# Attention in a fused transformer block: V kept in SBUF, the causal mask of the maxima on VectorE, P times V in one block per unit

### What is the reference?

```python
q, k, v = x @ wq.T, x @ wk.T, x @ wv.T           # each (B, H=16, S=1024, Dh=16)
scores = einsum('bhqd,bhkd->bhqk', q, k) / sqrt(16)
scores = where(tril(ones((S, S))), scores, -inf)
out = einsum('bhqk,bhkd->bhqd', softmax(scores), v) @ wo.T
```

### What was edited?

V stays in SBUF for all batches (`keep["v"]`, float32), written by ScalarE in the projection. The tile with ones is filled by GpSimd in attention: a copy for each group, three groups ahead. The loads of the first two groups are issued, then the first rows of maxima, then the loads of the other two groups. A diagonal maxima block is no longer masked by a product; VectorE adds the mask (float32, 128 x 512, zeros ahead of the diagonal part) and reduces in one instruction. The eight products with V of a unit are issued together, after the third step of the next unit.

```diff
-                        nc.scalar.activation(va[n][:, :, 0:DH], ps[:, V + n, 0:D].rearrange("p (h d) -> p h d", h=H),
-                                             ACT.Copy).then_inc(s["v_ready"], 1)
+                        nc.scalar.activation(keep["v"][:, bass.ds(pb, 1), pu * NB + n, :].rearrange("p a c -> p (a c)"),
+                                             ps[:, V + n, 0:D], ACT.Copy).then_inc(s["v_ready"], 1)
...
-                sp.dma_start(vs[g][:], dram["v"][bass.ds(b, 1), g].rearrange("a p k c -> (a p) k c")).then_inc(m_loaded[g], 16)
...
-            for g in range(NG):
+            for g in range(2):
                 load(g, 0)
             store_maxima(0, FIRST_TURN // MXB + 1)
+            for g in range(2, NG):
+                load(g, 0)
...
-                on_diagonal = k0 + n == (qt + 1) * P
-                ins = nc.tensor.matmul(ps[:, MX + v, 0:n], qs[g][0:PRODUCTS * DH, head, qt * P:(qt + 1) * P],
-                                       ks[g][0:PRODUCTS * DH, head, k0:k0 + n], start=True, stop=not on_diagonal)
-                if on_diagonal:
-                    ins = nc.tensor.matmul(ps[:, MX + v, n - P:n], keep["identb"][:], keep["mask"][:], start=False, stop=True)
-                ins.then_inc(s_done[v], 1)
+                nc.tensor.matmul(ps[:, MX + v, 0:n], qs[g][0:PRODUCTS * DH, head, qt * P:(qt + 1) * P],
+                                 ks[g][0:PRODUCTS * DH, head, k0:k0 + n], start=True, stop=True).then_inc(s_done[v], 1)
...
+                for kt, col in keys:
+                    q0, n = queries(qb, kt)
+                    for head in range(HPG):
+                        ins = nc.tensor.matmul(ps[32 * head:32 * head + 32, O, q0 - qb * BLK:BLK],
+                                               vs[g][:, kt, head], prob[s % 2][:, head, col:col + n],
+                                               start=kt == 0, stop=kt == (qb + 1) * NB - 1, skip_group_check=True)
+                ins.then_inc(pv_done[s % 2], 1)
...
-                if s and head % 2:
-                    weigh(i, g, s - 1, head // 2)
+                if s and head == WEIGH:
+                    weigh(i, g, s - 1)
...
+                    if s == DIAG[0] and (g == 0 or not isinstance(b, int)):
+                        pl.wait_ge(pv_done[1], FREE + NU // 2 * i)
+                        take_v((g - 1) % G, b if g == 0 else b + 1)
+
+            def take_v(g, b):
+
+                hold(pl, held)
+                nc.gpsimd.tensor_copy(vs[g][:, :, :, 0:DH], keep["v"][:, bass.ds(b, 1), :, g * HPG * DH:(g + 1) * HPG * DH].rearrange(
+                    "p a k (h d) -> p (a k) h d", h=HPG)).then_inc(vs_ready, 1)
...
-                nc.vector.tensor_reduce(out, ps[:, MX + v, 0:n], AX.X, ALU.max, negate=True).then_inc(s_used[v], 1)
+                if k0 + n == (qt + 1) * P:
+                    hold(dve, held)
+                    nc.vector.tensor_tensor_reduce(masked[v][:, 0:n], ps[:, MX + v, 0:n], keep["mask"][:, BLK - n:], -1.0, -MASKED,
+                                                   ALU.add, ALU.min, out).then_inc(s_used[v], 1)
+                else:
+                    nc.vector.tensor_reduce(out, ps[:, MX + v, 0:n], AX.X, ALU.max, negate=True).then_inc(s_used[v], 1)
```

More of the change, by code:

```diff
@@ L128, in modulation @@
         loads = [(wmod, dram["wmod"]), (keep["wq"], dram["wq"]), (keep["wk"], dram["wk"]), (keep["wv"], dram["wv"])]
-        FILLS = 13
+        FILLS = 11
         @block.sync
@@ L146, in _ @@
             nc.gpsimd.memset(keep["ident"][:], 0.0).then_inc(filled, 1)
-            nc.gpsimd.memset(keep["identb"][:], 0.0).then_inc(filled, 1)
             nc.gpsimd.memset(keep["mask"][:], 0.0).then_inc(filled, 1)
@@ L150, in _ @@
             nc.gpsimd.memset(keep["ones"][:], 1.0).then_inc(filled, 1)
[L151 to L156, removed]
+            pl.wait_ge(filled, 5)
+            nc.gpsimd.affine_select(out=keep["ident"][:], in_=keep["ident"][:], pattern=[[-1, P]], compare_op=ALU.not_equal,
+                                    fill=1.0, base=0, channel_multiplier=1).then_inc(filled, 1)
+            nc.gpsimd.affine_select(out=keep["mask"][:, BLK - P:], in_=keep["mask"][:, BLK - P:], pattern=[[-1, P]], compare_op=ALU.is_ge,
                                     fill=MASKED, base=0, channel_multiplier=1).then_inc(filled, 1)
@@ L228, in project @@
         rest = [pool.sb(f"rest{n}", [P, BLK], F32) for n in range(4)]
-        va = [pool.sb(f"va{n}", [P, H, 2 * DH], F32) for n in range(NB)]
         shift = pool.sb("shift", [P, 2, KC], F32)
@@ L237, in project @@
         names = ("stats_ready", "mv_ready", "var_ready", "std_ready", "rstd_ready", "xhat_ready", "xt_done", "shift_ready", "ht_ready",
-                 "qk_done", "high_ready", "rest_ready", "mid_ready", "low_ready", "v_done", "v_ready", "ones_ready", "held",
+                 "qk_done", "high_ready", "rest_ready", "mid_ready", "low_ready", "v_done", "v_ready", "held",
                  "rows_done", "rows_copied", "gate_step", "rows_ready", "rows_stored")
         s = {n: pool.sem(n) for n in names}
-        x_loaded, qk_stored, v_stored = pool.sems("x_loaded"), pool.sems("qk_stored", 4), pool.sems("v_stored", NB)
+        x_loaded, qk_stored = pool.sems("x_loaded"), pool.sems("qk_stored", 4)
         block = ctx.enter_context(nc.Block())
@@ L264, in step @@
                         sp.dma_start(dst.rearrange("a t h d s -> (a h d) t s"), parts[n][:]).then_inc(qk_stored[n], 16)
[L265 to L268, removed]
             for u in range(2):
@@ L278, in _ @@
                 sp.wait_ge(qk_stored[n], 16 * 2 * B)
-            for n in range(NB):
-                sp.wait_ge(v_stored[n], 16 * 2 * B)
         @block.tensor
@@ L364, in step @@
                     take_mid(3)
+                    pb, pu = b - 1 + u, 1 - u
                     for n in range(NB):
                         act.wait_ge(s["v_done"], 4 * (j - 1) + n + 1)
-                        if not early:
-                            act.wait_ge(v_stored[n], 16 * (j - 1))
-                        nc.scalar.activation(va[n][:, :, 0:DH], ps[:, V + n, 0:D].rearrange("p (h d) -> p h d", h=H),
-                                             ACT.Copy).then_inc(s["v_ready"], 1)
+                        nc.scalar.activation(keep["v"][:, bass.ds(pb, 1), pu * NB + n, :].rearrange("p a c -> p (a c)"),
+                                             ps[:, V + n, 0:D], ACT.Copy).then_inc(s["v_ready"], 1)
             deviation(0)
-            act.wait_ge(s["ones_ready"], NB)
             blocks(act, step)
@@ L385, in step @@
                         nc.gpsimd.tensor_tensor(low[n], rest[n][:], mid[n], ALU.subtract).then_inc(s["low_ready"], 1)
-            for n in range(NB):
-                nc.gpsimd.memset(va[n][:, :, DH:], 1.0).then_inc(s["ones_ready"], 1)
             blocks(pl, step)
@@ L473, in attend @@
         ks = [pool.sb(f"ks{u}", [P, HPG, S], BF16) for u in range(NG)]
-        vs = [pool.sb(f"vs{u}", [P, KT, P], F32) for u in range(NG)]
+        vs = [pool.sb(f"vs{u}", [P, KT, HPG, 2 * DH], F32) for u in range(NG)]
         prob = [pool.sb(f"prob{w}", [P, HPG, 2 * BANK], F32) for w in range(2)]
@@ L480, in attend @@
         out_sb = [pool.sb(f"out_sb{w}", [P, BLK], F32) for w in range(2)]
+        masked = [pool.sb(f"masked{v}", [P, BLK], BF16) for v in range(3)]
         ps = pool.ps()
@@ L488, in attend @@
         pv_done, o_used, o_stored = pool.sems("pv_done"), pool.sem("o_used"), pool.sems("o_stored")
-        ones_ready, held = pool.sem("ones_ready"), pool.sem("held")
+        ones_ready, vs_ready, held = pool.sem("ones_ready"), pool.sem("vs_ready"), pool.sem("held")
         block = ctx.enter_context(nc.Block())
@@ L497, in attend @@
         LOADS, OUTS = 2 * PRODUCTS, HPG + 1
-        FREE = 1
+        FREE, WEIGH = 1, 2
         assert NM * HPG == 2 * STEPS and NU % 2 == 0 and (STEPS - AHEAD) * 2 == NM
@@ L606, in maxima_rows, with weigh @@
                                     keep["ident"][:]).then_inc(s_done[TB], 1)
-            def weigh(i, g, s, half):
+            def weigh(i, g, s):
                 qb, keys = UNITS[s]
[L611 to L625, removed]
+                for v in range(2):
+                    pe.wait_ge(exp_done[v], FREE + i * (STEPS // 2) + HPG * (s + 1) // 2)
+                if s in DIAG:
+                    pe.wait_ge(cut_done, i * HPG * len(DIAG) + HPG * (DIAG.index(s) + 1))
+                if keys[0][0] == 0:
+                    pe.wait_ge(o_used, FREE + 2 * i + qb)
+                    pe.wait_ge(vs_ready, NG + i + 1)
+                for kt, col in keys:
[5 more added lines that the diff above has]
+                ins.then_inc(pv_done[s % 2], 1)
             def step(b, g, c, nxt, more):
@@ L632, in step @@
                 if c == 0:
-                    pe.wait_ge(m_loaded[g], 48 * (b + 1))
+                    pe.wait_ge(m_loaded[g], 32 * (b + 1))
                 if c == AHEAD and more:
@@ L661, in body @@
```

(19 more changed lines are left out.)

### What did one profiled run look like?

One profiled execution on the slowest core, in us unless ns is written; L12 is line 12 of the kernel. 1 busy time (PEld: TensorE's weight loads), 2 busy tenths in 40 slices (PEclk: granted clock), 3 DMA queues, 4 the chain that ended last, 5 costly groups with the idle time before them and its releaser, 6 DMA issues. The chain is left out here.

```text
span 1238.2 us, 23450 instructions
## 1 busy us (share of the span) xinstructions
PE 1051.5 (85%) x6538; PEld 643.7 (52%) x6539; DVE 799.8 (65%) x1955; ACT 540.9 (44%) x866; POOL 458.4 (37%) x569
## 2 busy tenths in 40 slices
PE   4998469998999899999993677830899999999995
PEld 2555124343344334444421455630688888888885
DVE  3664468886788778888821588778655555555553
ACT  1565006665566666666681122224433333333331
POOL 1344402221122112222222178773255555555554
PEclk8999559999999999999996777555899999999998
DMA  4687980444444444444003657642244444444443
GB/s 153 218 274 248 150 131 7 80 83 80 75 78 81 80 77 78 82 80 79 11 15 112 208 206 250 235 152 79 39 80 81 80 81 81 80 81 81 77 83 54
DMA packets 103393, 133.09 MB, mean 107 GB/s; under 512 B 13993, under 2 KB 77614, under 8 KB 102162
## 3 DMA queue, kind: packets, MB, share of 16 engines
q1 hardware_dynamic: 86610, 105.01, 35.7%
q0 software_dynamic: 16704, 27.08, 12.0%
HBM read 82.79 MB, written 48.99 MB: 106 GB/s over the span
## 5 line engine op out<-in xcount | busy, mean ns | idle before, releaser
L687 ACT ACTIVATE att_prob<-att_ps 128x384 f32<-128x384 f32 (+2 forms) x384 | 298.7, 812 | 217.9 <-PE att_ps L645 217.7
L745 DVE TENSOR_REDUCE att_negmax<-att_ps 128x1 f32<-128x512 f32 (+3 forms) x512 | 293.2, 587 | 113.8 <-PE att_ps L595 68.3
L595 PE MATMUL att_ps<-att_ks,att_qs 96*128 96x512 bf16 (+3 forms) x768 | 257.8, 348 | 47.7 <-DMA att_ks<-k_parts 21.8
L726 POOL TENSOR_SCALAR_AFFINE_SELECT att_prob<-att_prob 128x256 f32<-128x256 f32 x256 | 103.9, 406 | 412.6 <-ACT att_prob L687 412.3
L645 PE MATMUL att_ps<-att_qs,att_ks 98*128 98x512 bf16 (+3 forms) x768 | 244.5, 330 | 1.8 <-ACT att_prob L687 1.3
L595 PEld LDWEIGHTS att_ps<-att_ks,att_qs 96*128 96x128 bf16 x768 | 76.3, 99 | 226.3 <-issue 117.2
L621 PE MATMUL att_ps<-att_prob,att_vs 128*32 128x512 f32 (+3 forms) x1536 | 165.2, 503 | 1.8 <-POOL att_prob L726 1.7
L1374 POOL DMA_INDIRECT exp_gb<-batch_gates,exp_batch x71 | 69.6, 980 | 171.3 <-DVE exp_y L1391 98.8
L1365 POOL DMA_INDIRECT out<-exp_y,exp_token x71 | 112.9, 1590 | 28.3 <-issue 21.1
L745 DVE TENSOR_REDUCE att_negmax_far<-att_ps 128x1 f32<-128x128 f32 (+3 forms) x256 | 122.8, 480 | 0.1
L1285 PE MATMUL exp_ps<-wuh,exp_xth 128*128 x284 | 119.7, 422 | 1.1 <-DVE exp_xtl L1396 1.1
(11 more groups left out here) (168 smaller groups left out, 1562.8 us busy)
## 6 DMA issues: line engine op xcount, KB each, us to landing
att_qs<-q_parts SPq DMA_DIRECT2D x96, 128.0 KB, 4.6
att_ks<-k_parts SPq DMA_DIRECT2D x96, 128.0 KB, 7.5
exp_x<-x_by_expert SPq DMA_DIRECT2D x71, 129.0 KB, 2.1
v_tiles<-prj_va SPq DMA_DIRECT2D x32, 256.0 KB, 3.5
att_vs<-v_tiles SPq DMA_DIRECT2D x16, 512.0 KB, 9.4
wu<-in_wu SPq DMA_DIRECT2D x8, 1024.0 KB, 7.0
q_parts<-prj_parts SPq DMA_DIRECT2D x16, 384.0 KB, 2.6
k_parts<-prj_parts SPq DMA_DIRECT2D x16, 384.0 KB, 2.7
```

Source lines behind the costliest of these rows:

```text
L595: ins = nc.tensor.matmul(ps[:, MX + v, 0:n], qs[g][0:PRODUCTS * DH, head, qt * P:(qt + 1) * P], ks[g][0:PRODUCTS * DH, head, k0:k0 + n], s ...
L687: nc.scalar.activation(prob[s % 2][:, head, 0:n], ps[:, ST + 2 * (c % 2):ST + 2 * (c % 2) + 2, :].rearrange("p a n -> p (a n)")[:, 0:n], A ...
L726: nc.gpsimd.affine_select(out=both, in_=both, pattern=[[0, 2], [1, P]], compare_op=ALU.is_ge, fill=0.0, base=0, channel_multiplier=-1).the ...
L745: nc.vector.tensor_reduce(out, ps[:, MX + v, 0:n], AX.X, ALU.max, negate=True).then_inc(s_used[v], 1)
```

### What were the times without the change?

| what | before |
|---|---|
| time, median of 3 runs (lowest to highest) | 1238.21 us (1236.33 to 1241.02) |
| the profiled execution, and its span | 1240.81 us, 1238.2 us |
| busy over the span: TensorE, VectorE, ScalarE, GpSimd | 1051.5, 799.8, 540.9, 458.4 us |
| mean granted TensorE clock | 0.897 of full speed |
| projection, TensorE busy from 30 to 110 us | 80 of 80 us |
| TensorE waiting for the first K tiles of attention (ends about 141 us) | 21.8 us |
| TensorE busy 640 to 660 us, 660 to 680 us (end of attention) | 15.62, 3.75 us |
| one maxima reduction, 128 / 256 / 384 / 512 columns | 287 / 423 / 555 / 686 ns |
| VectorE, product of two operands of 512 columns, one in PSUM (L1408) | 687 ns |
| exponential of 1024 / 896 / 384 columns | 1026 / 916 / 493 ns |
| a maxima product of 384 columns, its start to the next product's start (402.28 to 402.45 us) | 0.17 us |
| V stored: 32 DMAs of 256 KB; V loaded: 16 DMAs of 512 KB | 3.5 and 9.4 us from issue to landing |
| Q and K loaded: 192 DMAs of 128 KB | 4.6 and 7.5 us |

### Faster or slower?

The edit cost 2.6% of the run time.

| | before | after |
|---|---|---|
| time, median (lowest to highest) | 1237.66 us (1236.33 to 1241.02), 4 runs | 1270.18 us (1267.4 to 1272.55), 4 runs |
| ratio to before, 95% interval | | 1.0258 (1.0228 to 1.0287): slower |
| span of the profiled execution | 1238.2 us | 1269.0 us |
| mean granted TensorE clock | 0.897 | 0.892 |
| first exponential of attention starts | 182.72 us | 169.79 us |

Attention begins 12.9 us earlier and ends 27.9 us later; what follows it takes 580.0 us before and 582.9 us after. So all of the loss, and more, arises inside the 16 groups.

What follows compares the result with a forecast made beforehand. TensorE was taken to set the pace in attention (busy 444.15 of 460 us). Mask -29, switches -10, stalls +13, maxima loads -8, V -4, slower first maxima +2 sum to -36 us: 1202 us, range 1184 to 1226.

Steps and rivals of the forecast that it cites:

- the charge for the block: Attention, products with V: the block of eight holds TensorE some 1.8 us; 13 us over the kernel charged for stalls.
- just in balance: VectorE beside the block: five of a unit's eight maxima taken in the remaining 2.7 us, about 0.5 us each plus latency.
- The mask: TensorE in attention: removing 512 mask products, each holding it about 0.057 us, saves 29 us.
- the masked reduction costs little more on VectorE: Masked rows on VectorE: two-operand form adds 0.06 us each, 2 us a group, from 23 to 25 us.
- The rival of the prediction: VectorE: masked reduction costs 0.3 us more than plain, over 32 us a group, sets the pace: about 1275 us; slower 0.05.
- The switches: TensorE, P times V: 0.1 us for filling and draining at each switch; 96 fewer switches save 10 us.
- The start of attention: Attention's start: maxima rows no longer queue behind four groups' loads, 8 us back; V gives 4; slower first maxima cost 2.
- 4 us from V: Start of attention: V is neither stored nor loaded, saving 4 us.
- 2 us back: Start of attention: the slower first maxima cost 2 us.
- The sum: Whole kernel: -29 -10 +13 -8 -4 +2 = -36 us, giving 1202 us.

Runs made afterwards that it cites:

- the kernel with V kept alone: Changed kernel with mask by TensorE product and two blocks of four again, keeping only V in SBUF and the earlier rows of maxima: 1230.14 us, ratio 0.9919.

### Why was the prediction wrong?

**The main cause.** The products with V issued as one block of eight cost 48.5 us, more than the rest of the change saved. With everything else of the change kept and two blocks of four put back, the kernel took 1221.66 us instead of 1270.18; with the block of eight and the mask by product it took 1273.07, against 1230.14 with two blocks of four and the mask by product, which is 43 us within one set of runs. The block holds TensorE for 1.85 us (255.46 to 257.31 in the profile of the changed kernel) in which neither VectorE nor ScalarE gets new scores, and then both need them at once: behind one such block VectorE had stood idle for 1.09 us and ScalarE for 1.81 us. TensorE's busy share in attention fell from 97% to 90% (444.15 and 415.55 of 460 us) although VectorE and ScalarE were each busy less as well.

**The step that failed** is the charge for the block. The prediction held that eight maxima per unit, three buffered, were "just in balance" with the remaining time, and charged 13 us over the kernel for stalls; set against 10 us saved in switches, the merge was to be nearly neutral (+3 us). It measured +48.5 us. Three things are in that number, the first two seen in the traces, the third in part argued:

- *TensorE's cover of another wait, not seen in the diff.* Before, four products with V stood right behind the transpose of the maxima and ran while VectorE cut the rows. The block went one slot ahead of the transpose, and TensorE stood still 1.22 us in each of 13 groups between 200 and 640 us. With only that one of the six blocks moved behind the transpose the gaps vanished from the trace and the kernel took 1256.38 us, 14 us less (four executions, 1249.28 to 1260.60).
- *The clock, also not in the sum.* Six of these 13 gaps were followed within 2 to 3 us by a granted clock of 0.50 (1.2 GHz), which made a group 1.6 us longer each time; that is about 10 us of the profiled execution, an estimate from 6 x 1.6. With all six blocks issued one step later neither the gaps nor these dips were in the trace, and the mean clock of ten executions was 0.900 to 0.906 against 0.891 to 0.896. A gap alone does not decide it: with the same gap left in and the other five blocks moved, two of 13 were followed by a dip. The Trainium skill, "TensorE: Matmul & The Clock Gate", section "A second HAM failure mode: psum-queue depth-cycling", says that a TensorE which "micro-idles between MM groups frequently enough" goes back and forth between its two clocks; this trace agrees in so far as it has 1.22 us gaps and eight dips between 200 and 640 us against two before, while seven of the 13 gaps brought none.
- *Both engines run empty behind a block.* The balance counted VectorE alone, and ScalarE, with its two pairs of banks, runs empty too. With the maxima scores of the next step put between the two fours, TensorE's weight loads waited 42 us less for VectorE and 29 us more for ScalarE, and the kernel gained 3 us, no more than sets of runs differ. No run gave ScalarE its scores within the block, so that it is the engine that matters there is argued and not shown. With all six blocks one step later the kernel took 1234.28 us, still 12.6 us over two blocks of four, and a group 30.2 us instead of 28.3; part of that is given back at the loop edges, where the block kernel loses less.

Why the other five blocks are cheaper by 24 us one step later is only placed, not explained, and stays open: the traces show where the time is less (last group, loop edges, dips, 0.5 us a group), not which buffer's turn makes it so.

**The mask.** The prediction took 29 us off for 512 removed products of 0.057 us each. With two blocks of four it was worth 8.5 us (1221.66 against 1230.14). A group fell from 29.4 to 28.3 us, not by the 1.8 us of the products: TensorE was busy 29.69 of 30 us with the products and 29.24 of 30 without, and its weight loads waited for VectorE's reductions 8.6 us in 60 instead of 5.4; and the loop edges took longer (36.4 and 36.7 us instead of 36.4 and 35.3). So this term was the second that was sized wrong, by 20.5 us. That the masked reduction costs little more on VectorE was right as to its duration and busy time: 684 ns for 512 columns against 686, and 4.8 us of busy time over the whole span. Beside the block of eight it still had a price: with the mask left out of the maxima altogether the kernel took 1253.75 us, 16 us less. What that would be beside two blocks of four no run shows. The rival of the prediction, a masked reduction that makes VectorE the bottleneck at 1275 us, hit the time but not the cause: with those same reductions and two blocks of four the kernel was faster than before, and with no mask at all but the block of eight it was still 1253.75 us.

**The switches.** 10 us were to be saved by 96 fewer. One four of 512 columns takes 1.00 us (401.91 to 402.91 in the kernel with V kept alone), the block of eight of 512 columns 1.85 us, so a merge saves TensorE 0.15 us, 14 us at most over the kernel's 96. The 10 us were near that, but TensorE stood idle longer than this in the same stretch, so they did not show in the time.

**The start of attention.** Predicted: 8 us from the row of maxima that no longer queues behind the loads of four groups, 4 us from V, 2 us back; together 10 us. Measured: the first exponential 12.9 us earlier, and 11.4 us in the time of the kernel with only these parts (1230.14 against 1241.59). The sum of this step was right; how much each of its three parts gave was not measured apart. The queue shows the first plainly: the maxima rows took 13.2 us from issue to landing before, 1.9 us after.

**The sum.** Predicted were -36 us, measured +32.5, which is 68.5 apart. The block makes 45.5 of them (+48.5 instead of +3, stalls less switches), the mask 20.5 (-8.5 instead of -29), the start of attention -1.4 (-11.4 instead of -10). The 4 us that are left are the difference between the kernel before in the two sets of runs (1237.66 and 1241.59). That the steps add up so well proves nothing by itself: each is the difference between two kernels in a row, from the kernel before to the changed one.

### What carries over to other kernels?

Read the order of the queue, not only its sum. A block of work can be the cover under which another engine finishes something that comes back to the same engine; before moving or merging it, look at what stands right behind each transpose or similar hand-over, and who will fill that place. And where one engine feeds two others through a few banks, the length of the longest run of work that feeds neither has to be set against what both have buffered, not against the average busy shares.

### What did the runs show that was not expected?

- Gaps of only 1.22 us in an otherwise busy TensorE were followed by a granted clock of 0.50 in 6 cases of 13. In the kernel that moved the five other blocks and kept these gaps, it was 2 cases of 13, though TensorE was busy 54.61 of 60 us against 54.59. In the kernel that moved only the block beside the transpose there was no such gap, and its profiled execution had no dip between 200 and 640 us outside the two loop edges.
- The masked reduction is two instructions in the trace (485 ns on average and an accumulator read of 83 ns), but the second runs beside the next instruction, so that 512 of them added 4.8 us of busy time and not 42 (3.5 us between the two kernels with two blocks of four, 806.2 against 802.7). The Trainium skill, "VectorE: DVE Perf Modes", section "Two Vector instructions with no wait between them", says of an operation that also writes out its accumulator that it "is two instructions, the main one and an accumulator read"; the trace agrees.
- At the edges of the loop over batches a group takes 6 to 8 us longer in the kernels with two blocks of four (two gaps, of 1.46 and 2.83 us in the kernel before at 300.9 and 305.5 us, and then a dip of the clock), but 1 to 3 us longer with the block of eight a step later, where one gap of 1.08 or 1.10 us was left at each edge.
